# Audio tower on one core: the set-up of the third layer's stacked bias rows moved from VectorE to GpSimd and ScalarE

### Which function is being tuned?

```python
y = conv(x, w, stride=2, depthwise) + b                  # 375 tokens out
h = prelu((y - mean) * rsqrt(var + 1e-3) * gamma + beta)  # mean, var over tokens and channels
q, k, v = split(layernorm(h) @ W_qkv + b_qkv)             # q, k centred over the channels
k2 = l2norm_over_tokens(k*k / (sum(k*k) + 1e-7)); q2 = l2norm(q*q / (sum(q*q) + 1e-7))
h = h + (v + q2 @ (k2.T @ v) / sqrt(375)) @ W_out + b_out
f = layernorm(h)
top_w, top_i = top_k(softmax(relu(f @ router_w1 + router_b1) @ router_w2 + router_b2), 2)
h1 = relu(f @ expert_w1[e] + expert_b1[e])                # six experts, all computed
h2 = relu(h1 @ expert_w2[e] + expert_b2[e])
out = h + sum_over_the_two(softmax(top_w) * (h2 @ expert_w3[e] + expert_b3[e]))
```

### Which lines change?

VectorE no longer lays out, scales and splits the rows. The copies into `b3_of` and `b2_of` go to GpSimd at the very start, with one broadcast copy per expert in place of three; `b3` is loaded straight into its tile, by a DMA that stands last, behind the second pair's input, since the tile is zeroed first. The eight matmuls move from the end of step 0 on TensorE to ahead of the matmuls of `SET`. ScalarE negates `b2`, scales the rows in six copies, and makes the high part and its negative; GpSimd adds the parts. The reductions for `own_row` stay on VectorE but go ahead of step 0. TensorE's wait for the parts in step 1 falls away.

```diff
-            (kv_row[:, 0:C], w["b_k"]), (rank_in[:, :], const["rank"]), (b3_in[:, :], w["b3"][0:E]),
+            (kv_row[:, 0:C], w["b_k"]), (rank_in[:, :], const["rank"]),
...
+        weight_loads.append((b3[0:E, :], w["b3"][0:E]))
@@ SyncE
             load(0, 0)
-            for dst, src in weight_loads:
+            for dst, src in weight_loads[:-1]:
                 sp.dma_start(dst, src).then_inc(s_w, 16)
             load(1, 1)
+            sp.wait_ge(s_fill, FILLS - 2)
+            for dst, src in weight_loads[-1:]:
+                sp.dma_start(dst, src).then_inc(s_w, 16)
@@ GpSimd, start of step 0
+                if begun:
+                    pool.wait_ge(s_c, 32)
+                    for part in range(3):
+                        pool.tensor_copy(b3_of[0:E, part * ROWS + G:part * ROWS + ROWS].rearrange("p (b e j) -> p b e j", b=2, e=E),
+                                         ident[0:E, 0:E].unsqueeze(1).unsqueeze(3).to_broadcast([E, 2, E, NT]))
+                    for e in range(E):
+                        half = slice(C * (e % 2), C * (e % 2) + C)
+                        i = pool.tensor_copy(
+                            b2_of[half, e // 2, 0:3 * ROWS].rearrange("p (c r) -> p c r", c=3)[:, :, G:ROWS].rearrange(
+                                "p c (b e j) -> p c b e j", b=2, e=E)[:, :, :, e, :],
+                            b2[half, e // 2:e // 2 + 1].unsqueeze(2).unsqueeze(3).to_broadcast([C, 3, 2, NT]))
+                    i.then_inc(LAID.sem, 1)
@@ GpSimd, ahead of the power of the batch norm
+                if begun:
+                    pool.wait_ge(B3.sem, B3.at("minus", 0))
+                    nc.gpsimd.tensor_tensor(b3_parts[:, :, :, :], b3_mix[:, :, :, :], b3_minus[:, :, :, :], ALU.add).then_inc(B3.sem, 1)
@@ TensorE, behind the second half's transposes, ahead of SET and the batch mean
+                if begun:
+                    pe.wait_ge(s_w, 16 * len(weight_loads))
+                    pe.wait_ge(LAID.sem, LAID.at(0))
+                    nc.tensor.matmul(bk[0][:, 0:C], b3_of[:, :], b3[:, :], start=True, stop=False)
+                    for j in range(J):
+                        i = nc.tensor.matmul(bk[0][:, 0:C], b2_of[:, j, :], w3[:, j, :], start=False, stop=j == J - 1)
+                    i.then_inc(B3.sem, 1)
...
-                    if opening(p1):
-                        pe.wait_ge(B3.sem, B3.at("parted", 0))
...
-                if begun:
-                    pe.wait_ge(B3.sem, B3.at("parts", 0))
-                    (the same four matmuls)
@@ ScalarE
+                    nc.scalar.activation(b2_neg[:, :], b2[:, :], ACT.Copy, scale=-1.0)
...
+                if begun:
+                    act.wait_ge(OWN.sem, OWN.at("owned", 0))
+                    act.wait_ge(B3.sem, B3.at("mixed", 0))
+                    for j in range(NT):
+                        for b in range(2):
+                            i = nc.scalar.activation(b3_mix[:, j, b, :], bk[0][:, 0:C], ACT.Copy,
+                                                     scale=own_row[:, 2 * j + b:2 * j + b + 1])
+                    i.then_inc(B3.sem, 1)
+                    act.wait_ge(B3.sem, B3.at("spread", 0))
+                    nc.scalar.activation(b3_high[:, :, :, :], b3_mix[:, :, :, :], ACT.Copy).then_inc(B3.sem, 1)
+                    act.wait_ge(B3.sem, B3.at("high", 0))
+                    nc.scalar.activation(b3_minus[:, :, :, :], b3_high[:, :, :, :], ACT.Copy, scale=low_part[:, :]).then_inc(B3.sem, 1)
@@ VectorE, ahead of step 0
+            V.tensor_reduce(low_part[:, :], ident[:, 2 * ROWS:3 * ROWS], AX, ALU.add, negate=True)
+            (the reductions of row_of and own_gate, and own_row)
@@ VectorE, in step 0
-                if begun:
-                    dve.wait_ge(s_w, 16 * len(weight_loads))
-                    (low_part, row_of)
-                    V.tensor_copy(b3[0:E, :], b3_in[:, :])
-                    V.tensor_scalar(b2_neg[:, :], b2[:, :], -1.0, None, ALU.mult)
-                    for part in range(3):
-                        here = slice(part * ROWS + G, part * ROWS + ROWS)
-                        for e in range(E):
-                            half = slice(C * (e % 2), C * (e % 2) + C)
-                            V.tensor_copy(b2_of[half, e // 2, here].rearrange("p (b e j) -> p b e j", b=2, e=E)[:, :, e, :],
-                                          b2[half, e // 2:e // 2 + 1].unsqueeze(2).to_broadcast([C, 2, NT]))
-                        V.tensor_copy(b3_of[0:E, here].rearrange("p (b e j) -> p b e j", b=2, e=E),
-                                      ident[0:E, 0:E].unsqueeze(1).unsqueeze(3).to_broadcast([E, 2, E, NT]))
-                    (own_gate, own_row)
...
-                if begun:
-                    dve.wait_ge(B3.sem, B3.at("mixed", 0))
-                    (b3_mix, b3_high and b3_parts, three instructions of 128x384)
```

More of the change, by code:

```diff
@@ L96, in audio_tower @@
         w3 = sb("w3", [128, J, C])
-        b3_in = sb("b3_in", [E, C])
         b3 = sb("b3", [128, C])
@@ L105, in audio_tower @@
         b3_high = sb("b3_high", [128, NT, 2, C], F16)
+        b3_minus = sb("b3_minus", [128, NT, 2, C], F16)
         b3_parts = sb("b3_parts", [128, NT, 2, C], F16)
@@ L184, in audio_tower @@
         SET = Chain(sem("setup"), "vw vwc bq bqc mean scaled centred bias low_bias high low")
-        B3 = Chain(sem("third_bias"), "rows parts chosen mixed spread high parted")
+        B3 = Chain(sem("third_bias"), "mixed spread high minus parted")
+        OWN = Chain(sem("own_rows"), "rows chosen owned")
+        LAID = Done(sem("third_bias_laid"))
         WR2 = Done(sem("wr2_laid"))
@@ L446, in step @@
                     nc.gpsimd.tensor_tensor(ln2[:, 2, :], ln2[:, 1, :], minus_half[0:TP, :], ALU.pow).then_inc(RSTD2.sem, 1)
+                if begun:
+                    pool.wait_ge(B3.sem, B3.at("minus", 0))
+                    nc.gpsimd.tensor_tensor(b3_parts[:, :, :, :], b3_mix[:, :, :, :], b3_minus[:, :, :, :], ALU.add).then_inc(B3.sem, 1)
+                if on2:
                     pool.wait_ge(HIGH2.sem, HIGH2.at(p2))
@@ L911, in _ @@
             dve.wait_ge(s_fill, FILLS + 3)
+            V.tensor_reduce(low_part[:, :], ident[:, 2 * ROWS:3 * ROWS], AX, ALU.add, negate=True)
+            V.tensor_reduce(row_of[:, :], ident[:, 0:3 * ROWS].rearrange("p (c r) -> p r c", c=3), AX, ALU.add
+                            ).then_inc(OWN.sem, 1)
+            dve.wait_ge(OWN.sem, OWN.at("rows", 0))
+            V.tensor_reduce(own_gate[:, :].rearrange("p (j b) -> p j b", b=2),
+                            row_of[:, G:ROWS].rearrange("p (b e j) -> p j b e", b=2, e=E), AX, ALU.add
+                            ).then_inc(OWN.sem, 1)
+            dve.wait_ge(OWN.sem, OWN.at("chosen", 0))
+            V.tensor_tensor(own_row[:, :].rearrange("p (j b) -> p j b", b=2),
+                            own_gate[:, :].rearrange("p (j b) -> p j b", b=2),
+                            row_of[:, 0:G].rearrange("p (b j) -> p j b", b=2), ALU.add).then_inc(OWN.sem, 1)
             def per_token(col, n=C):
```

### What did one profiled run look like?

One profiled execution on the slowest core, in us unless ns is written; L12 is line 12 of the kernel. 1 busy time (PEld: TensorE's weight loads), 2 busy tenths in 40 slices (PEclk: granted clock), 3 DMA queues, 4 the chain that ended last, 5 costly groups with the idle time before them and its releaser, 6 DMA issues.

```text
span 346.1 us, 6652 instructions
## 1 busy us (share of the span) xinstructions
PE 302.2 (87%) x2096; PEld 206.1 (60%) x2096; DVE 278.2 (80%) x989; ACT 231.6 (67%) x536; POOL 173.9 (50%) x181
## 2 busy tenths in 40 slices
PE   1316667869999999999999999999999999998883
PEld 1215555747585858585858585858585857564341
DVE  6696638678989898989898989898989898765731
ACT  3234364579797979797979797979797978564320
POOL 0022364457575756565656565656565656553000
PEclk9999986689999999999999999999999999999999
DMA  4311000025352626272617261726162633425250
GB/s 109 81 39 34 17 2 0 2 66 116 73 131 64 143 68 137 48 157 61 141 42 160 58 144 44 158 51 151 44 158 46 156 87 71 100 59 131 70 116 22
DMA packets 43897, 29.02 MB, mean 84 GB/s; under 512 B 26888, under 2 KB 43880, under 8 KB 43880
## 3 DMA queue, kind: packets, MB, share of 16 engines
q1 hardware_dynamic: 43736, 28.80, 36.5%
q10 hardware_dynamic: 144, 0.01, 0.0%
HBM read 25.44 MB, written 3.36 MB: 83 GB/s over the span
## 4 chain that ended last, share of the span: by engine, by line
PE 75%; DVE 10%; ACT 5%; DMA 3%; issue 2%; POOL 2%; SPq 1%; DVEq 0%; ACTq 0%; POOLq 0%
PE bt L580 9%; PE bx L684 4%; PE bs L678 4%; PE bh L531 3%; PE bs L691 3%; PE bh L490 3%; PE bt L717 3%; PE bs L651 3%; PE bh L517 3%; PE bh L498 3%; PE bs L634 3%; PE bh L512 2%; PE bh L706 2%; DMA gb<-spread_gates 2%; PE bx L505 2%
## 5 line engine op out<-in xcount | busy, mean ns | idle before, releaser
L453 POOL TENSOR_TENSOR bn<-bn,minus_half 128x1 f32<-128x1 f32 x16 | 9.0, 561 | 55.0 <-DVE bn L1024 55.0
L580 PE MATMUL bt<-e2g,w 128*64 128x375 f32 x192 | 33.8, 486 | 1.2 <-DVE e2g L952 1.1
L449 POOL TENSOR_TENSOR hl<-t,hl 125x384 f16<-125x384 f32 x16 | 19.5, 1220 | 27.6 <-ACT hl L780 27.6
L427 POOL TENSOR_TENSOR at<-at,minus_half 125x6 f32<-125x6 f32 x16 | 21.3, 1333 | 19.5 <-DVE at L1124 19.5
L430 POOL TENSOR_TENSOR ln<-ln,minus_half 125x6 f32<-125x6 f32 x16 | 21.3, 1331 | 12.3 <-DVE ln L1156 12.3
L446 POOL TENSOR_TENSOR ln<-ln,minus_half 125x6 f32<-125x6 f32 x16 | 21.3, 1329 | 8.5 <-DVE ln L938 8.4
L580 PEld LDWEIGHTS bt<-e2g,w 128*64 128x64 f32 x192 | 12.3, 135 | 17.7 <-issue 15.1
L433 POOL TENSOR_TENSOR h<-hvb,att 125x384 f32<-125x384 f32 x16 | 18.7, 1166 | 7.9 <-DVE att L1189 7.9
L798 ACT ACTIVATE e_out<-bt 128x375 f32<-128x375 f32 x16 | 7.7, 484 | 21.9 <-PE bt L583 21.9
L822 ACT ACTIVATE yn<-y,bn 128x375 f32<-128x375 f32 x16 | 14.5, 903 | 11.6 <-DVE bn L1043 11.5
L742 ACT ACTIVATE xT<-bx 128x375 f32<-128x375 f32 x16 | 13.6, 851 | 10.4 <-PE bx L483 9.5
(11 more groups left out here) (256 smaller groups left out, 1095.5 us busy)
## 6 DMA issues: line engine op xcount, KB each, us to landing
gb<-spread_gates SPq DMA_DIRECT2D x64, 281.2 KB, 5.6
x_in<-x_dram SPq DMA_DIRECT2D x64, 93.8 KB
out_dram<-y_out SPq DMA_DIRECT2D x32, 93.8 KB
spread_gates<-gateT SPq DMA_DIRECT2D x16, 17.6 KB
const_in<-squares_const SPq DMA_DIRECT2D x1, 192.0 KB, 2.4
stack<-stack_dram SPq DMA_DIRECT2D x1, 192.0 KB
w<-w_dram SPq DMA_DIRECT2D x1, 192.0 KB
stack<-stack_dram SPq DMA_DIRECT2D x1, 96.0 KB
```

The costliest lines, as they stand in the source:

```text
L427: nc.gpsimd.tensor_tensor(at[:, 1, :], at[:, 0, :], minus_half[0:TP, :], ALU.pow).then_inc(Q_RLEN.sem, 1)
L449: nc.gpsimd.tensor_tensor(hl2[:, slot, :, 1, :], t2[:, slot, :, :], hl2[:, slot, :, 0, :], ALU.subtract).then_inc(LOW2.sem, 1)
L580: nc.tensor.matmul(bt[b * C:(b + 1) * C, 0:T], w3[:, j, :], e2g[:, slot, j, b * NT:(b + 1) * NT, :], start=j == 0, stop=False, skip_group_ ...
```

### What were the times without the change?

| what | before |
|---|---|
| time, median of 3 (lowest, highest) | 349.24 us (348.65, 350.32) |
| the profiled execution: time, span | 347.89 us, 346.1 us |
| mean granted TensorE clock | 0.975 |
| TensorE busy | 302.2 us (87%) |
| VectorE busy | 278.2 us (80%) |
| ScalarE busy | 231.6 us (67%) |
| GpSimd busy | 173.9 us (50%) |
| the chain that ended last | PE 75%, DVE 10%, ACT 5%, DMA 3% |

### What did the forecast say?

Latency, not throughput, was taken to bound step 0: 5.6 us at the batch mean, 6.4 us at the normalised output, less 3.65 given back, 2.8 us; pipeline start some 2.2 us late, so 351.4 us, range 348.3 to 353.2.

### What happened to the run time?

Run time stayed within half a per cent, up by 0.39%.

| what | before | after |
|---|---|---|
| time, median of 22 runs each (lowest, highest) | 349.12 us (347.57, 353.61) | 350.40 us (349.26, 355.13) |
| the profiled execution: span | 346.1 us | 348.1 us |
| VectorE busy | 278.2 us | 272.2 us |
| ScalarE busy | 231.6 us | 234.4 us |
| GpSimd busy | 173.9 us | 176.2 us |

The ratio is 1.0039, with a 95% interval of 1.0025 to 1.0054: the changed kernel is slower by 1.4 us (by 1.3 us if the two medians are compared), a small loss and one that the interval keeps clear of zero. The medians in the table are of all runs, while the ratio leaves out two runs of each kernel that were in a slower state of the chip. VectorE was relieved of 6.0 us.

What follows compares the result with a forecast made beforehand.

Steps and rivals of the forecast that it cites:

- the first layer norm's reduction: Step 0, VectorE: the layer norm of pair 0 comes 2.8 us late, 6.4 less the 3.65 given back.
- The likeliest case named: Whole kernel: slower by over 0.5%, chance 0.58, against 0.32 for within 0.5% and 0.10 for faster.
- the end of the wait for all weights: Step 0, TensorE and ScalarE: b3 loads behind the second pair's input, ending near 16.6 not 11.71, 4.9 us later.
- the batch mean's matmul: Step 0, TensorE: 4.9 + 2.0 - 1.3 = 5.6 us later.
- the power of the batch norm: Step 0: taken at 16.27 before, now behind GpSimd's sum; the first pair's normalised output is 6.4 us late.
- the second pair's transposes: Step 0: they had slack on the copy of the same tile, so they slip less, about 1.6 us.
- The matmuls ahead of the batch mean: Step 0, TensorE: all eight stack matmuls take 2.0 us, against 1.30 us of slack before the batch mean.
- GpSimd's sum ahead of the power: Step 0: after ScalarE's eight copies, GpSimd's sum of the parts ends about 0.8 us after the power could start.
- What relieving VectorE gives back: Step 0, first layer norm: taking the stacked rows off VectorE frees at most 26.07 - 22.42 = 3.65 us.
- The slip between step 0 and step 1: Start of the full pipeline: slips between the layer norm's 2.8 and the transposes' 1.6, some 2.2 us.
- Nothing in the later steps changes: Steps after the start of the full pipeline: no change there beyond the slip of some 2.2 us.
- The way to the other side: Step 0: late load lands in time or its wait is hidden; 3.65 us won, 345.6 us; faster by over 0.5%: 0.10.

### Why was the prediction right, and which of its terms were off?

**The main cause: one load of 1.5 KB behind the second pair's input.** The change moved the load of the third bias behind four input transfers in the same DMA queue, but TensorE and ScalarE still wait for all weights at one semaphore. That wait ended at 15.88 us instead of 11.71. With this load alone put back ahead of the input, the changed kernel took 345.81 us, 0.986 of the kernel before, and every row of step 0 behind the wait came 4.5 us sooner; the kernel before with the late load alone took 352.58 us, 1.009. So the measured loss of 1.4 us is a loss of about 4.5 us at the start, paid back in large part by relieving VectorE: at the first layer norm's reduction the early load with the new order is 2.93 us ahead of the kernel before, and the late load turns that into 1.54 us behind. Of the 4.5 us, 3.2 are the later issue, since SyncE issued the four input transfers first in 3.50 us, and 1.3 the longer way in the queue. The Trainium skill says on the page "DMA: Bandwidth & Descriptors", section "Queues, rings and completion order", that each DMA engine takes the descriptors of a ring in order; the traces agree, as the small load, issued at 12.75, ended the wait only at 15.88, half a microsecond after the DMA traffic stopped at 15.4, and 3.13 us after its issue began instead of 1.88.

**Direction and size.** The prediction was 351.4 us, slower by 2.2 us. The measured 350.40 us is slower by 1.4 us (0.39%, interval 0.25% to 0.54%). The direction and the cause held, and so did the range of 348.3 to 353.2 us. The likeliest case named, slower by over 0.5%, was somewhat too strong: the loss is within 0.5% by its middle, and the interval reaches just past it.

How late the changed kernel was at each step of the sum, in us, in two pairs of profiles (the first profile of each kernel, and the second of each; the changed kernel's wait ended at 15.88 us in one and 16.61 in the other, with the same code):

| what is late in the changed kernel | said | first pair | second pair |
|---|---|---|---|
| the end of the wait for all weights | 4.9 | 4.17 | 4.78 |
| the batch mean's matmul | 5.6 | 4.69 | 5.37 |
| the power of the batch norm | 6.4 | 5.17 | 5.85 |
| the first layer norm's reduction | 2.8 | 1.54 | 2.22 |
| the second pair's transposes | 1.6 | 0.34 | 1.02 |
| the reduction of `k_sq` in step 1 | 2.2 | 0.80 | 1.49 |

**The wait for all weights: 4.9 us late was said, 4.2 and 4.8 came.** The end of the second pair's input was taken as 16.4 us, with the wait over 0.2 us behind it. The traffic stopped at 15.4 and 16.1, and the wait ended 0.5 us behind it. The input's issue began at 9.20 and 9.60 us instead of 9.91 and 9.97. About 0.34 us of that is the issue of the small load, which no longer stands ahead, and the sum had left this out; the rest differs from one execution to another. A load that leaves a place in a queue lets what was behind it be issued sooner.

**The matmuls ahead of the batch mean: 0.7 us was said, 0.5 and 0.6 came.** 2.0 us for the eight less 1.3 us of slack was the term. TensorE took 15.88 to 17.78, 1.9 us, for the eight. With the load put back early, the mean started at 14.21 against 14.00 in the kernel before: the batch norm's input was ready at 13.8, so most of the matmuls fit into the gap, and the wait for the weights ended 0.3 us sooner. With the late load, which has used the gap up by itself, the same matmuls cost their full 1.9 us (3.21 us late without them, 4.69 with them, though the wait ended 0.41 us sooner).

**GpSimd's sum ahead of the power: 0.8 us was said, about 0.5 came.** The power was 0.48 us later than the mean in both pairs. The variance was ready at 20.75 + 0.14 = 20.89 us, and the power began at 21.44, when the sum had ended: 0.55 us, where in the kernel before it began 0.15 us behind the variance.

**What relieving VectorE gives back: 3.65 us of freed wait was said, and 3.63 was won.** The layer norm's reduction used to come 3.65 us after its input; now it comes right behind it. With the load early, the reduction starts at 23.14 instead of 26.07 us, 2.93 sooner, which is 3.63 less the 0.7 of the new order. Part of what was freed seems to have been waiting and not work: one of the first copies that left VectorE took 1.77 us where the next one took 0.17, while GpSimd subtracted the low part of the weights from 20.71 to 22.60. The two copies are from the kernel before's chain of waits, GpSimd's line from its timeline:

```profile
20.86 1.77 DVE b_of L1111
22.64 0.17 DVE b_of L1111
```

```profile
20.71 1.89 POOL L456 TENSOR_TENSOR stack_lo<-stack,stack_hi 128x898 f16<-128x898 f32 x1 [3.88 <-ACT stack_hi L826]
```

**The slip between step 0 and step 1: 2.2 us was said, 0.80 and 1.49 came.** Here the prediction was furthest off, but mostly by what it had added up before. From the layer norm on, its steps nearly held: it took the transposes to be 1.2 us less late than the layer norm, and they were 1.20 us less late in both pairs; it took the start of the full pipeline to be 0.6 us less late, and the reduction of `k_sq` was 0.74 and 0.73 us less late. These 0.74 us can be read. In the kernel before, ScalarE still copied the second pair's input when the first pair's scaled values were ready at 28.83, and took them up only at 29.27; in the changed kernel it took them up at once (30.38, 30.41), which is worth 0.41 us. GpSimd's subtraction of the low part took 1.25 us in the kernel before, beside VectorE's work on the third bias, and 0.91 in the changed one, another 0.34 us.

**"Nothing in the later steps changes": it failed in the profiles, and the times do not show the failure.** Between step 1 and step 2 the changed kernel lost another 1.1 us in the first pair of profiles and 1.3 in the second. The six attention matmuls of step 1 took 1.68 us instead of 0.94, and the next pair's transposes behind them 0.83 instead of 0.48. The six took 0.94 in both profiles of the kernel before, 1.68 or 1.69 in all four others, the changed kernel twice, the changed kernel with the early load, and the kernel before with the late load alone. As the last has the old order of work, the new order is not needed for it. It goes with TensorE's clock: where the trace records the level, the short ones ran at a granted clock of 1.00 (2.4 GHz; the second profile of the kernel before, 46.71 to 47.65 us) and the long ones at 0.50 (1.2 GHz; the kernel before with the late load, 49.94 to 51.62 us). In the first profiles the record reads 1.00 over both lengths, and there it cannot be taken as the level. The page "TensorE: Matmul & The Clock Gate" of the Trainium skill, section "Part 1: The HAM clock gate (the "warmup" mystery)", says that the gate follows how busy the engine has been lately and that its timing varies with the phase in which the work falls. The traces agree that it is not fixed by the code: the six matmuls that sum the fourth powers of k in step 1 took 0.85 us in one profile of the kernel before and 1.51 in the other, although they began within 0.3 us of each other.

So it is not shown that the short attention matmuls belong to the kernel before. Both its profiled executions (347.89 and 348.79 us) were faster than its medians of 349.12 and 349.56 us, and the times do not show the later loss: the kernel before with the late load alone is 3.28 us late in step 1 and 3.0 us slower by its median, the changed kernel with the early load 3.67 us ahead and 3.75 us faster by its median, the changed kernel 0.80 and 1.49 us late and 1.4 and 1.6 us slower by its two ratios. What decides in a given execution stays open; a run that moves the first steps by small amounts and changes nothing else was not made.

**The way to the other side was real.** The prediction named 345.6 us for a load whose wait is hidden. With the load moved ahead of the input, the kernel took 345.81 us. The two figures meet in part by luck. The prediction let the 3.65 us be won whole and left its own costs of the new order out, 0.7 us for the matmuls and 0.8 for the sum, which an early load does not take away; with them it would have named 347.1 us. The new order did cost 0.7 us in step 0, and the slack that follows gave 0.74 back by step 1 (31.87 against 35.54 at the reduction of `k_sq`, 3.67 us sooner). The medians say 3.75 us; the interval of the ratio, from four runs, is wide, 2.7 to 7.2 us. The spans of the profiles, 344.3 against 346.1 and 347.0 us, are only 1.8 and 2.7 us apart.

### What carries over to other kernels?

Work moved off a busy engine in the prologue wins only if its inputs do not arrive later: where one semaphore counts all weights, the last load of the list sets the start of everything behind it, and here a load of 1.5 KB behind 375 KB of input moved that start by more than 4 us. Before such a move, read in the trace when the load can be issued, when the queue's traffic stops, and who waits for the shared count; then keep the small load ahead, as was measured here, or give it a semaphore of its own, which no run here tried. When work is put ahead of a critical matmul, look for the gap that it can fill: here 1.9 us of matmuls cost about 0.5 us while the gap was there, and all of it once the gap was used. And before a difference of 1 us behind the start is put down to a change, compare it with the medians: here two profiles of the same code differed by 0.7 us at the start.

### What did the runs show of the hardware?

- A load of 1.5 KB issued behind four input transfers ended its wait 3.1 us after its issue began (12.75 to 15.88; 3.2 and 3.1 us in two other profiles); issued ahead of them, 1.9 us (9.51 to 11.39). Its issue took SyncE 0.94 us behind them and 0.34 ahead, and the issue of the four transfers (375 KB) 3.4 to 3.8 us.
- Six copies of 64x18 on GpSimd took 1.43 us together, 0.24 us each; the eighteen copies of 64x6 that they replace took 1.05 us for each undisturbed six on VectorE. One VectorE copy beside GpSimd's 1.89 us subtraction took 1.77 us instead of 0.17.
- The same six matmuls of step 1 took 0.94 us in two profiles and 1.68 or 1.69 us in four. The granted clock recorded over them was 1.00 for the short ones of one profile and 0.50 for the long ones of another, but in other profiles it was recorded as 1.00 over both lengths. Windows of the first profile of the kernel before and, below it, of the changed kernel:

```profile
46.00:48.00 2.00, 1.27 (x10) 1.03 (x9) 0.57 (x4) 1.12 (x3) 1.33 (x1) 1.00 0.00 0
```

```profile
46.00:48.00 2.00, 1.27 (x6) 0.97 (x6) 0.85 (x3) 1.13 (x4) 0.89 (x1) 1.00 0.00 0
```

In the same busy time the kernel before has ten matmuls, the changed one six. So here a recorded 1.00 was not enough to tell the level, and the lengths of the matmuls were needed.
